# A mixture-of-experts transformer layer on one core: three tensor_reduce operations for the negated maxima, and the maxima's scores spread unevenly over the rounds

## What was changed

The negated maxima are made by three tensor_reduce operations, two of them over the piece maxima (the maximum, and the negated and rounded one), the third a negated sum of these two, instead of a tensor_reduce, a tensor_scalar and a scalar_tensor_tensor. The plain scores S, four in every round before, are now four or five in the full rounds by turns, and 4, 4, 3 and 2 in a chunk's four diagonal rounds; their lead is counted in scores (76, which is 19 rounds of four) instead of rounds. The order in a round follows the number: a round of five begins and ends with an S, and in rounds of three and two some T follow each other directly.

```diff
--- before.py
+++ after.py
@@ -620,11 +620,13 @@
 KQ = 3 * DH
 KM = KQ + 2
 
-AHEAD = 19
+AHEAD = 76
 
 PR, AR, SU, TR = 16, 8, 3, 3
 
-ORDER = "TSTSTSTS"
+DIAG, FULL = (4, 4, 3, 2), (4, 5)
+
+ORDERS = {2: "TTSTTS", 3: "TSTTSTS", 4: "TSTSTSTS", 5: "STSTSTSTS"}
 
 TOGETHER = (2, 2, 2, 2)
 
@@ -682,13 +684,18 @@
                 r, ahead = r + NR, ahead + 1
             at.setdefault((r, slot), []).append((kind, ahead, n, k))
 
+        placed, made = 0, {}
         for r in range(NR):
-            for x, kind in enumerate(ORDER):
-                h = ORDER[:x].count(kind)
+            c, kb = self.rounds[r]
+            count = FULL[kb % len(FULL)] if kb < TPC * c else DIAG[kb - TPC * c]
+            for x, kind in enumerate(ORDERS[count]):
                 if kind == "T":
-                    put(r, x / 2, "T", r, h)
+                    put(r, 0.4 * x, "T", r, ORDERS[count][:x].count("T"))
                 else:
-                    put(r - AHEAD, x / 2, "S", 2 * r + h // 2, h % 2)
+                    i = placed + AHEAD
+                    put(r - NR * (i // (2 * self.NS)), 0.4 * x, "S", i % (2 * self.NS) // 2, i % 2)
+                    made[i // 2 % self.NS] = r - NR * (i // (2 * self.NS))
+                    placed += 1
             put(r + 1, 4, "V", r)
         for n, (r, _, _) in enumerate(due):
             put(r, 5, "Z", n)
@@ -697,7 +704,7 @@
                 put(r, h + 0.5, "A", n, h)
         for c in range(CPB):
             last = next(u for u in reversed(range(self.NS)) if self.units[u][0] == c)
-            done = last // 2 + 1 - AHEAD
+            done = made[last] + 1
             put(done, 3.6, "W", c)
             end = self.base[c + 1]
             put(end + 1, 1.5, "Co", c)
@@ -828,8 +835,7 @@
         zf = sb("z_inverse", [P, 2, CH], f32)
         ot = sb("attn_out", [P, 2, CH], f32)
         mx = sb("piece_max", [P, 2, QUAD, TPC, CPB], f32)
-        m4 = sb("row_max", [P, 2, QUAD, TPC], f32)
-        mneg = sb("neg_max_parts", [P, 2, 2, QUAD, TPC], f32r)
+        mparts = sb("max_and_neg_parts", [P, 2, 3, QUAD, TPC], f32r)
         mrow = sb("neg_max_turned", [P, 2, DH], f32)
         xrow = sb("xn_tile", [P, D], f32)
         place = sb("row_index", [P, 2], i32)
@@ -993,20 +999,20 @@
 
                         done = own * CPB + c + 1
                         dve.wait_ge(s_used, own * 2 * NS + i + 1)
-                        nc.vector.tensor_reduce(m4[:, s, :, :], mx[:, s, :, :, 0:c + 1], AX, ALU.max)\
+                        pieces = mx[:, s, :, :, 0:c + 1]
+                        nc.vector.tensor_reduce(mparts[:, s, 0, :, :].bitcast(f32), pieces, AX, ALU.max)\
                             .then_inc(m4_done, 1)
-
+                        nc.vector.tensor_reduce(mparts[:, s, 1, :, :], pieces, AX, ALU.max, negate=True)\
+                            .then_inc(m_hi, 1)
                         dve.wait_ge(m4_done, done)
-                        top = m4[:, s, :, :]
-                        high, low = mneg[:, s, 0, :, :], mneg[:, s, 1, :, :]
-                        nc.vector.tensor_scalar(high, top, -1.0, None, ALU.mult).then_inc(m_hi, 1)
                         dve.wait_ge(m_hi, done)
-                        nc.vector.scalar_tensor_tensor(out=low, in0=top, scalar=-1.0, in1=high.bitcast(f32),
-                                                       op0=ALU.mult, op1=ALU.subtract).then_inc(m_lo, 1)
+                        nc.vector.tensor_reduce(mparts[:, s, 2, :, :].bitcast(f32),
+                                                mparts[:, s, 0:2, :, :].bitcast(f32).rearrange("p j h t -> p h t j"),
+                                                AX, ALU.add, negate=True).then_inc(m_lo, 1)
 
                         reached(dve, m_in[s], (own * 2 + c // 2) * 128)
                         dve.wait_ge(m_lo, done)
-                        nc.vector.transpose(mrow[:, s, :], mneg[:, s, :, :, :].bitcast(f32)
+                        nc.vector.transpose(mrow[:, s, :], mparts[:, s, 1:3, :, :].bitcast(f32)
                                             .rearrange("p j h t -> p (j h t)")).then_inc(m_turned, 1)
                     elif kind == "R":
                         if k == 0:
```

## What the kernel has to compute

```python
xn = _layernorm(x)
# attention, q and k after the rotary step
scores = jnp.einsum('bhqd,bhkd->bhqk', q, k) / np.sqrt(HEAD_DIM)
scores = jnp.where(causal, scores, -jnp.inf)
attn = softmax(scores)
o = jnp.einsum('bhqk,bhkd->bhqd', attn, v)
s = o @ W_out.T
# experts: the top two of eight by the router, weighted by a softmax of the two logits
ff_up, ff_gate = ragged_dot(...), ragged_dot(...)
ff_out = ragged_dot(silu(ff_gate) * ff_up, we_down, group_sizes)
g = silu(scatter_add(ff_out * weights))
out = x + s * g
```

## Where the time went without the edit

| | before |
|---|---|
| median of three runs | 4686.82 us |
| profiled execution, its own time | 4686.36 us |
| span of the profile | 4684.7 us |
| busy: TensorE, VectorE, ScalarE, GpSimd | 94%, 64%, 51%, 51% |
| TensorE's mean granted clock | 0.967 |
| attention's maxima of S (L989), VectorE, 2560 | 1430.2 us, 604 ns each |
| attention's additions of 512 columns (L937), GpSimd, 1024 | 1210.1 us, 1209 ns each |
| attention's S and T matmuls (L1077, L1100), TensorE, 2560 each | 1043.0 and 1059.1 us |

### One profiled run, no edit

One profiled execution on the slowest core, in us unless ns is written; L12 is line 12 of the kernel. 1 busy time (PEld: TensorE's weight loads), 2 busy tenths in 40 slices (PEclk: granted clock), 3 DMA queues, 4 the chain that ended last, 5 costly groups with the idle time before them and its releaser, 6 DMA issues. The chain is left out here.

```text
span 4684.7 us, 95249 instructions
## 1 busy us (share of the span) xinstructions
PE 4396.5 (94%) x27420; PEld 2916.6 (62%) x27420; DVE 3010.8 (64%) x5276; ACT 2385.7 (51%) x4767; POOL 2400.9 (51%) x2520
## 2 busy tenths in 40 slices
PE   7999977999999999999999999979999999999888
PEld 5777754444444444444444454459999999999633
DVE  4555547767777677776777777636666666666565
ACT  2222222555555555555555555556666666666411
POOL 2333343777777777777777777731111111111353
PEclk9999986999999999999999999989999999999899
DMA  4555555323333133332333323147777777777797
GB/s 178 183 183 183 187 179 111 79 56 98 87 98 85 45 97 92 93 87 54 88 96 89 85 64 81 38 151 234 235 236 235 236 236 235 233 234 235 235 341 272
DMA packets 365131, 710.25 MB, mean 152 GB/s; under 512 B 37456, under 2 KB 70352, under 8 KB 358480
## 3 DMA queue, kind: packets, MB, share of 16 engines
q1 hardware_dynamic: 292544, 529.74, 38.4%
q0 software_dynamic: 26880, 88.10, 5.7%
q10 hardware_dynamic: 45456, 89.14, 5.1%
HBM read 495.05 MB, written 210.76 MB: 151 GB/s over the span
## 5 line engine op out<-in xcount | busy, mean ns | idle before, releaser
L1048 ACT ACTIVATE attend_probsT<-attend_t_psum 128x512 f32<-128x512 f32 (+3 forms) x2560 | 1261.6, 536 | 1088.9 <-PE attend_t_psum L1100 1019.7
L989 DVE TENSOR_REDUCE attend_piece_max<-attend_s_psum 128x1 f32<-128x512 f32 (+3 forms) x2560 | 1430.2, 604 | 560.7 <-PE attend_s_psum L1077 546.4
L937 POOL TENSOR_TENSOR attend_prob_sums<-attend_probsT 128x512 f32<-128x512 f32 (+1 forms) x1024 | 1210.1, 1209 | 542.1 <-ACT attend_probsT L1048 541.1
L1077 PE MATMUL attend_s_psum<-attend_operands_k_rows,attend_operands_q_rows 96*128 96x512 f32 (+3 forms) x2560 | 1043.0, 411 | 97.1 <-DVE attend_piece_max L989 95.8
L1100 PE MATMUL attend_t_psum<-attend_operands_q_rows,attend_operands_k_rows 98*128 98x512 f32 (+3 forms) x2560 | 1059.1, 416 | 3.4 <-ACT attend_probsT L1048 3.3
L1244 POOL TENSOR_TENSOR experts_hidden_part<-experts_hidden,experts_hidden_part 128x256 fp32r<-128x256 f32 x288 | 235.4, 817 | 1075.4 <-ACT experts_hidden_part L1286 1075.4
L1222 DVE TENSOR_TENSOR experts_weights_part<-experts_raw,experts_weights_part 128x512 fp32r<-128x512 f32 x876 | 629.8, 751 | 159.3 <-ACT experts_weights_part L1217 142.2
L1100 PEld LDWEIGHTS attend_t_psum<-attend_operands_q_rows,attend_operands_k_rows 98*128 98x128 f32 x2560 | 501.8, 196 | 311.9 <-ACT attend_probsT L1048 150.3
L1110 PE MATMUL attend_o_psum<-attend_probsT,attend_operands_v_blocks 128*32 128x512 f32 (+3 forms) x5120 | 614.7, 553 | 3.2 <-ACT attend_o_sum L1054 3.0
L1077 PEld LDWEIGHTS attend_s_psum<-attend_operands_k_rows,attend_operands_q_rows 96*128 96x128 f32 x2560 | 514.2, 201 | 150.4 <-DVE attend_piece_max L989 118.7
L1217 ACT ACTIVATE experts_weights_part<-experts_raw 128x512 fp32r<-128x512 f32 x876 | 506.2, 618 | 22.7 <-DMA experts_raw<-in_wg 21.6
(11 more groups left out here) (134 smaller groups left out, 4311.2 us busy)
## 6 DMA issues: line engine op xcount, KB each, us to landing
experts_raw<-in_wg SPq DMA_DIRECT2D x73, 1024.0 KB, 5.2
experts_raw<-in_wu SPq DMA_DIRECT2D x73, 1024.0 KB, 5.1
experts_raw<-in_wd SPq DMA_DIRECT2D x73, 1024.0 KB, 6.2
attend_operands_k_rows<-kT_parts SPq DMA_DIRECT2D x48, 1024.0 KB, 13.8
attend_operands_q_rows<-qT_parts SPq DMA_DIRECT2D x192, 256.0 KB, 5.5
experts_x_rows<-sorted_rows SPq DMA_DIRECT2D x73, 512.0 KB, 7.4
expert_rows<-experts_y_rows ACTq DMA_DIRECT2D x72, 512.0 KB, 7.7
qT_parts<-project_rotated_part SPq DMA_DIRECT2D x128, 256.0 KB
```

The source lines that it names most:

```text
L937: nc.gpsimd.tensor_tensor(dst, first, pt[:, b % PR, 0:w], ALU.add).then_inc(added, 1)
L989: nc.vector.tensor_reduce(mx[:, s, h, t, piece:piece + 1], s_ps[i % SU][:, 0:w], AX, ALU.max).then_inc(s_used, 1)
L1048: nc.scalar.activation(pt[:, i % PR, 0:w], t_ps[i % TR][:, 0:w], ACT.Exp, scale=SCALE)\
L1077: last = nc.tensor.matmul(dst[:, 0:w], qt[c][0:KQ, h, t * P:(t + 1) * P], kt[par][0:KQ, h, piece * CH:piece * CH + w], start=piece < c, st ...
```

## Measured

Faster: a run takes 3.2% less time than it did.

The changed kernel takes 4537.67 us, the median of four runs (4533.78 to 4539.81), against 4688.24 us before on the same chip (4682.15 to 4689.89). The ratio is 0.968, with a 95% interval of 0.9663 to 0.9697: 150.6 us less.

What follows compares the result with a forecast made beforehand. TensorE was taken to bound the attention stage; 94 us of waits and 25 us of slower matmuls made 119 us saved, with nothing to 5 us lost by spreading scores: 4568 us predicted, range 4548 to 4605.

Steps and rivals of the forecast that it cites:

- The stall and its cause: Attention: in about fifteen iterations the tensor_scalar negating 16 maxima takes 5.76 us, until GpSimd's additions end; the score matmul starts 6.25 us late.
- one remark: Attention, at the stalled tensor_scalar: GpSimd runs dry only because TensorE stands still; no size given.
- The size of the stalls: TensorE in attention: 15 x 6.25 = 94 us of waiting plus 15 x 1.7 = 25 us of slower matmuls, 119 us.
- The uneven rounds: Attention's rounds: spreading scores keeps matmul number and width, with almost no other TensorE wait to lose; nothing to 5 us lost.
- The feared loss in rounds of five: Attention's rounds of five scores: VectorE needs 3.0 us, just under TensorE's round; short waits worth 0 to 20 us in all.
- main risk: Rounds of five: VectorE late in every second full round, 192 losing 0.7 us each, 134 us, ending at about 4700 us.

## Review

### Why the forecast direction was right and the gain too small

The main cause of the measured 150.6 us is one VectorE operation that waited for GpSimd. Before, the tensor_scalar that negates 16 maxima took 5.7 to 5.8 us instead of 0.17 us once in each of 15 iterations, and TensorE, which bounds the attention stage, stood still behind it. With three tensor_reduce operations in place of the chain around it, and the rounds left as they were, the kernel took 4563.75 us against 4687.5: 123.8 us, four fifths of the gain, with the iteration of attention down from 145.00 to 137.03 us.

**The stall and its cause: right, but for one remark.** The forecast read the stall from the timeline: the operation ended when GpSimd's unbroken run of additions ended. All 64 tensor_scalars of the trace before agree: the 15 long ones are those that started with a GpSimd tensor_tensor running, and each ended within 0.05 us of the end of GpSimd's run; of the 49 that took 0.17 us or a little more, 48 started with GpSimd idle or with one of its indirect DMA operations running, and one in the last 0.1 us of a run of additions. The remark that GpSimd's run ends only because TensorE stands still was wrong: with the three tensor_reduce operations and the rounds of before, TensorE's gap at that place is only 1.04 us from start to start, and GpSimd's run still ends after the same multiplication and four additions, for 2.0 us. The Trainium skill's page "SBUF — State Buffer", section "Who interferes with whom", says that VectorE and GpSimd share a pair of ports, that a tensor_scalar and an operation with two SBUF inputs can contend for it, and that a tensor_reduce on this chip never does. The traces agree for each of the three kinds of operation: 5.76 us for the tensor_scalar, 5.55 us for a scalar_tensor_tensor when it was put in the third place of the chain (that kernel took 4679.99 us, so the gain was nearly all lost), and 0.23 us at most for every tensor_reduce. The same page of the Trainium skill, section "Summary: rules for kernel authors", has the second of two such instructions blocked until the first is finished; here VectorE stayed blocked through four more additions of GpSimd, and the measurement decides.

**The size of the stalls: right as a sum, by the luck of two errors that cancel.** The forecast was 15 x 6.25 us of waiting and 15 x 1.7 us of slow matmuls behind it, 119 us. Measured, with the operations changed alone, an iteration got 7.97 us shorter, 120 us in 15. But the gap before the late score shrank from 6.63 to 1.04 us, by 5.59, since 0.8 us of waiting for VectorE stayed at the same place, and the other 2.4 us came from the matmuls right behind the stall, which are slower than without it. The windows of the kernel before around one stall (us, busy us of TensorE, TensorE weight load, VectorE, ScalarE and GpSimd, granted clock) show it:

```profile
1366.00:1372.00 6.00, 0.07 (x1) 0.00 (x0) 5.86 (x4) 1.25 (x3) 5.08 (x5) 0.69 1.05 310
1372.00:1378.00 6.00, 5.70 (x21) 2.40 (x22) 3.32 (x6) 0.74 (x2) 0.00 (x0) 0.50 1.09 229
1378.00:1384.00 6.00, 6.00 (x35) 3.01 (x33) 4.88 (x10) 3.71 (x8) 2.42 (x2) 0.96 0.06 15
```

TensorE is idle for 6 us, and for the 6 us after that its clock is granted at 0.50, 1.2 GHz, then at 0.96.

**The uneven rounds: wrong, and this is the step that failed.** The forecast said that moving plain scores S out of the short rounds leaves the number and width of the matmuls as they are and that TensorE had almost no other wait to lose, so the uneven rounds would give nothing or lose up to 5 us. They gave 26.1 us (4563.75 to 4537.67), 1.95 us an iteration, and so the time fell below the range of 4548 to 4605 us. Two things were missed. The first is 0.78 us less waiting for VectorE: the list of waits of the kernel before was read for its long stalls, and what would stay at the same place once these were gone was not asked for. The second is 1.17 us of TensorE's own time, which stays when VectorE takes its maxima over the first 128 columns only, so that TensorE never waits for them (135.78 us an iteration with even rounds, 134.61 with uneven ones). The count and the width of the matmuls are the same, but not their neighbours: from start to start, a plain score of 512 columns took 0.28 us behind a transposed score T of 128 columns and 0.235 us among wide ones, and a round that began with an unmasked matmul of 512 columns paid 0.10 us more than one that began with a masked score. Counted over an iteration, these two make 1.05 of the 1.17 us; why the mask makes this difference stays open.

**The feared loss in rounds of five: it did not come.** The forecast had short waits worth 0 to 20 us there, and 134 us as its main risk. With the changed kernel TensorE waits for VectorE for 1.2 us in all by the list of waits, and for 0.47 us an iteration, 7 us in 15, by the comparison with the kernel whose maxima go over 128 columns only (135.08 and 134.61 us).

**How the two parts act together.** With the uneven rounds alone, and the tensor_scalar and scalar_tensor_tensor kept, the kernel took 4670.85 us, 16.7 us less than before: the long tensor_scalar stayed (5.18 us, at the end of the third chunk of queries, where it was before too), and at the end of the first chunk the scalar_tensor_tensor now met GpSimd's additions and took 1.19 us. What an operation that waits for GpSimd costs depends on where the schedule puts it against GpSimd's runs. In the traces of the kernel before, of this one and of the one with the scalar_tensor_tensor in the third place, it goes with the moment of the operation's start: all 46 tensor_scalars and scalar_tensor_tensors that started 0.41 us or more into a GpSimd tensor_tensor and at least 0.20 us before its end waited to the end of the run, all 15 that started 0.10 to 0.12 us into one waited for that one alone, and all 30 that started in the last 0.13 us of one took 0.17 or 0.18 us. Why the start decides stays open.

### What to carry to other kernels

A tiny operation whose mean is far above its usual duration is worth its list of single durations: here 15 of 64 took about 5.76 us, ended with another engine's run, and cost about 8 us of the bounding engine each. When VectorE and GpSimd work at the same time, small operations on SBUF operands that lie on the bounding engine's path are safer in a form that the traces show unaffected (a tensor_reduce with negation, here even for a difference of two rows). And where TensorE bounds a stage, the order of matmuls is itself a term of the sum: take the distance from start to start by neighbours, not only the count and the widths.

### What the runs showed of the hardware that was not expected

- An operation of VectorE that waited for GpSimd did not get its turn between two of GpSimd's back-to-back additions: 5.76 us over five GpSimd operations in the kernel before, 5.55 us with the scalar_tensor_tensor in the third place of the chain. With the uneven rounds alone it did at one other place, after 1.19 us; it had started 0.12 us into an addition.
- A T of 128 columns with its mask takes 0.19 us from start to start behind another such T, and a plain score of 512 columns behind it 0.28 instead of 0.235 us; an unmasked matmul of 512 columns that begins a round, behind output matmuls, takes 0.34 us.
- A wait of only 4.1 us also left TensorE at a granted clock of 0.50 (1.2 GHz) afterwards, in the kernel with the uneven rounds alone; the clock was granted at 1.00 in the stretch before it and during it.
